# The first expert stage by place: three tiles of 384 rows per expert instead of 39 tiles of 256

## The chip, the cores and the metric

One core of one Trainium2 chip runs the whole program. The time is what one execution takes on the device, in microseconds (us); of several executions the median is given. The engines have short names: PE is TensorE's matmuls and PEld its weight loads, DVE is VectorE, ACT ScalarE, POOL GpSimd, SP the SyncE queue that issues most transfers.

## What is computed

The program is a network of two layers. Layer 0 is a Mamba block and a mixture of eight experts, layer 1 a correlation mixer and another mixture of eight experts. The change is in layer 0's experts. Of the reference, what matters there (x is 4096 tokens of 256 values, H is 1024):

```python
gates = jax.nn.softmax(xf @ Wg.T, axis=-1)
topw, topi = jax.lax.top_k(gates, K)              # K = 2
C = int(round(K * T * CAP_RATIO / E))             # 1075
e_ord = topi.T.reshape(-1)
...
within = cnt < C                                  # cnt: place in the expert's queue
buf = jnp.zeros((E, C + 1, D), xf.dtype).at[e_ord, pos].add(x_disp)[:, :C]
h = jax.nn.gelu(jnp.einsum('ecd,edh->ech', buf, W1) + b1[:, None, :], approximate=False)
y = jnp.einsum('ech,ehd->ecd', h, W2) + b2[:, None, :]
...
out = jnp.einsum('tk,tkd->td', cw, y_tk)
```

So each of the 8192 pairs of a token and one of its two experts takes a place in that expert's queue; places from 1075 on are dropped. Layer 1's experts have no such limit.

## The kernel before

`program` runs eight stages one after the other: `setup`, `mamba`, `route` 0, `experts` 0, `mixer`, `route` 1, `experts` 1, `last`. Within a stage each engine has its own list of instructions, and semaphores order them; a stage ends on all engines before the next begins.

`route` gives every pair a slot. Its VectorE part is a chain in which each instruction waits for the one before (`link`). It counts the pairs of each expert, rounds each count up to tiles of `TS` = 256 rows, and lays the experts' tiles end to end. From that come the first slot of each expert (`base`) and, for each of the `NTILES` = 39 tiles, the expert that it belongs to (`keep["owner"]`). 39 tiles are enough for any distribution. Then one-hot rows of the slot's tile (`tile_id`, half of them on GpSimd, half on VectorE) and of its lane (`lane_hot`) go through TensorE, which turns them into `keep["source"]`: the token of each slot. `keep["get"]` is the way back.

`experts` always runs all 39 tiles. For tile `t`:

- SP reads the tile's owner and loads that expert's w1 (L904), b1 (L907), w2 (L910) and b2 (L919), 2 MB in all, into one of two sets of buffers.
- GpSimd gathers the tile's rows, two gathers of 128 (L932).
- ScalarE copies w1 (L946) and w2 (L950) to a rounded float32r (`HI`), and VectorE subtracts that from the original (L998, L1002) for the remainder (`LO`). The same split is made of the transposed rows xT (L956, L1006) and of the hidden values (L977, L1022). A product is then three matmuls, HI x HI, HI x LO and LO x HI (`product`, L1042).
- TensorE has three steps. `turn(t)` transposes the rows (four transposes, L1052). `up(t)` makes the hidden values in eight blocks of 128, 48 matmuls of 256 columns. `down(t)` makes the result, two blocks of rows, 48 matmuls of 256 columns. They run in the order `up(t)`, `turn(t + 1)`, `down(t - 1)`.
- ScalarE applies Gelu to each block (L971), VectorE adds b2 (L1013), and ScalarE's queue stores the result of the tile two back (L960).

The blocks of `up` stand in four PSUM banks of two blocks each, so a block waits for the Gelu of the same block of the tile before. The first tiles and the last are written out; the others run in a loop (`Fori`) with two tiles to a turn. `experts` 1 is the same function.

Of the kernel before, what the change touches and what calls it, by code (L numbers as in the profile page):

```python
# [9 lines left out]

# [670 lines left out]
def route(nc, io, keep, ly):  # L681


    with ExitStack() as ctx:
# [64 lines left out]
        def _(dve):  # L749
# [48 lines left out]
            link(V.tensor_scalar(cnt[:, :], inc[:, :, K * NT - 1], cap, None, ALU.min))  # L798

            link(V.tensor_tensor(cmp[:, :, :], wide(cnt[:, :], MAXT), iota[:, E:E + MAXT].unsqueeze(1).to_broadcast([P, E, MAXT]), ALU.is_gt))  # L800
            link(V.tensor_reduce(nt[:, :], cmp[:, :, :], AX.X, ALU.add))
            link(V.memset(base[:, :], 1.0))
            link(V.tensor_tensor_scan(end[:, :], base[:, :], nt[:, :], 0.0, ALU.mult, ALU.add))
            link(V.tensor_tensor(base[:, :], end[:, :], nt[:, :], ALU.subtract))
            link(V.tensor_scalar(base[:, :], base[:, :], float(TS), None, ALU.mult))
            tiles = iota[:, 24:24 + NTILES].unsqueeze(2).to_broadcast([P, NTILES, E])
            link(V.tensor_tensor(own[:, :, :], end[:, :].unsqueeze(1).to_broadcast([P, NTILES, E]), tiles, ALU.is_le))
            link(V.tensor_reduce(ownf[:, :], own[:, :, :], AX.X, ALU.add))
            link(V.tensor_scalar(keep["owner"][:, :], ownf[:, :], float(E - 1), None, ALU.min))
# [884 lines left out]
```

## Time and profile before

| | us |
|---|---|
| median of 3 runs | 3185.28 (3177.76 to 3185.59) |
| the profiled execution, as timed | 3186.91 |
| its span, first to last instruction | 3184.8 |
| granted TensorE clock, mean of the span | 0.916 |

| engine | busy us | share of the span |
|---|---|---|
| PE | 2639.6 | 83% |
| PEld | 1742.4 | 55% |
| DVE | 2397.0 | 75% |
| ACT | 1512.7 | 47% |
| POOL | 1050.1 | 33% |

These shares are means over stages with different limits. The profile's 40 slices of 79.6 us show this: Mamba fills VectorE up to the 16th slice, the first expert stage lies in slices 17 to 23, the mixer in 23 to 33, the second expert stage in 33 to 39. What the change is worth has to be read from the stage it touches. Transfers: 432 MB in all, of which `ex_w` (the expert weights, 1 MB each) is 156 issues over both expert stages.

### The profile page before, as it was taken

The numbers are of one execution on the slowest core, as the hardware profiler recorded it, in microseconds if no ns is written. First come the engines' busy times: TensorE is split into PE (matmuls) and PEld (weight loads), VectorE is DVE, ScalarE is ACT, GpSimd is POOL, SyncE is SP. The second block draws the span as 40 slices with busy tenths as digits, with TensorE's granted clock in tenths as the row PEclk, the third lists the DMA queues.
The fourth block names the chain that finished last, engine by engine and source line by source line (L and its number), as shares of the span: only waits on it lengthen the run. The fifth ranks groups of instructions, "written<-read, shape, count | busy, mean of one in ns | idle before, by whom it ended". The sixth has DMA issues, their size and how long they took to land. (4 is left out here: it accounts for less than half of the span.)

```text
span 3184.8 us, 36282 instructions
## 1 busy us (share of the span) xinstructions
PE 2639.6 (83%) x12216; PEld 1742.4 (55%) x12216; DVE 2397.0 (75%) x2227; ACT 1512.7 (47%) x2276; POOL 1050.1 (33%) x625
## 2 busy tenths in 40 slices
PE   5889899898988664799999459989898659999970
PEld 2334344343433222799999324444444349999970
DVE  1399999999999996677777277979777566777754
ACT  1554554555554431588888212222311117888850
...
GB/s 108 54 133 146 133 150 158 130 152 126 156 136 145 151 129 50 183 242 237 228 233 218 177 27 27 28 65 27 40 0 40 13 91 212 239 238 230 233 156 190
DMA packets 285784, 432.33 MB, mean 136 GB/s; under 512 B 28592, under 2 KB 186544, under 8 KB 285696
## 3 DMA queue, kind: packets, MB, share of 16 engines
...
## 5 line engine op out<-in xcount | busy, mean ns | idle before, releaser
L552 POOL TENSOR_TENSOR mam_w<-mam_w,mam_bc 128x1024 f32<-128x1024 f32 x256 | 601.6, 2350 | 578.2 <-DVE mam_wp L463 578.2
L469 DVE TENSOR_TENSOR_SCAN mam_w<-mam_dA,mam_wp 128x1024 f32<-128x1024 f32 x256 | 585.5, 2287 | 41.0 <-ACT mam_dA L361 11.0
L581 PE MATMUL mam_yacc<-mam_w,keep_ident 128*128 128x512 f32 x1024 | 510.6, 624 | 110.0 <-POOL mam_w L552 108.9
L1509 PE MATMUL mix_bank<-mix_prod,keep_ident 128*128 128x512 f32 x1024 | 470.2, 618 | 75.9 <-DVE mix_prod L1390 40.5
L1042 PE MATMUL ex_hp<-ex_xTs,ex_w1s 128*128 128x256 f32 x3744 | 462.2, 283 | 11.2 <-issue 7.8
L1042 PEld LDWEIGHTS ex_hp<-ex_xTs,ex_w1s 128*128 128x128 f32 x3744 | 454.3, 191 | 12.4 <-issue 8.2
L1042 PE MATMUL ex_yp<-ex_w2s,ex_hids 128*128 128x256 f32 x3744 | 459.3, 282 | 0.7 <-DVE ex_w2s L1002 0.7
L1042 PEld LDWEIGHTS ex_yp<-ex_w2s,ex_hids 128*128 128x128 f32 x3744 | 445.4, 189 | 1.1 <-DVE ex_w2s L1002 1.1
L932 POOL DMA_INDIRECT ex_xin<-s_h,keep_source x156 | 195.6, 1254 | 676.3 <-PE ex_tp L1052 646.8
L581 PEld LDWEIGHTS mam_yacc<-mam_w,keep_ident 128*128 128x128 f32 x1024 | 191.0, 196 | 387.8 <-POOL mam_w L552 194.7
L361 ACT ACTIVATE mam_dA<-mam_delta,mam_a_neg 128x511 f32<-128x511 f32 x512 | 332.5, 711 | 142.3 <-DVE mam_w L469 138.4
L1509 PEld LDWEIGHTS mix_bank<-mix_prod,keep_ident 128*128 128x128 f32 x1024 | 201.2, 199 | 329.3 <-issue 254.4
L463 DVE TENSOR_TENSOR mam_wp<-mam_du,mam_bc 128x1024 f32<-128x1024 f32 x256 | 331.5, 1295 | 19.9 <-issue 2.2
L971 ACT ACTIVATE ex_hid<-ex_hp,ex_b 128x256 f32<-128x256 f32 x624 | 257.9, 464 | 153.5 <-PE ex_hp L1042 153.5
L1022 DVE TENSOR_TENSOR ex_hids<-ex_hid,ex_hids 128x512 fp32r<-128x512 f32 x312 | 208.6, 689 | 113.1 <-ACT ex_hids L977 113.1
L998 DVE TENSOR_TENSOR ex_w1s<-ex_w,ex_w1s 128x2048 fp32r<-128x2048 f32 x78 | 178.8, 2293 | 102.8 <-ACT ex_w1s L946 102.8
L623 PE MATMUL mam_fb<-mam_xs,mam_w_conv 128*128 128x512 f32 x512 | 238.7, 592 | 3.5 <-ACT mam_raw L367 3.5
L1002 DVE TENSOR_TENSOR ex_w2s<-ex_w,ex_w2s 128x2048 fp32r<-128x2048 f32 x78 | 178.8, 2292 | 77.9 <-ACT ex_w2s L950 77.9
...
L977 ACT ACTIVATE ex_hids<-ex_hid 128x512 fp32r<-128x512 f32 x312 | 197.4, 633 | 14.3
L946 ACT ACTIVATE ex_w1s<-ex_w 128x2048 fp32r<-128x2048 f32 x78 | 148.2, 1900 | 90.2 <-DMA ex_b<-in_b 90.2
L725 POOL TENSOR_SCALAR rt_tile_id<-keep_iota,rt_tile 128x78 fp32r<-128x78 f32 x64 | 43.2, 686 | 389.9 <-DVE rt_tile L827 389.9
(224 smaller groups left out, 2789.0 us busy)
## 6 DMA issues: line engine op xcount, KB each, us to landing
ex_w<-in_w SPq DMA_DIRECT2D x156, 1024.0 KB, 6.1
mam_bc<-s_bc SPq DMA_DIRECT2D x256, 512.0 KB, 4.8
...
```

The lines of the kernel that those rows point to most:

```text
L361: ins = nc.scalar.activation(dA[q % 4][:, m, 1:], delta[par][:, m0 + m, 1:], ACT.Exp, scale=a_neg[:, m0 + m, n:n + 1])
L463: nc.vector.tensor_tensor(wp[:, :, :], du[par][:, m0:m0 + 2, :], bn, ALU.mult).then_inc(bu_ok.sem, 1)
L469: nc.vector.tensor_tensor_scan(w[q % 4][:, :, :].rearrange("p m t -> p (m t)"), dA[q % 4][:, :, :].rearrange("p m t -> p (m t)"), wp[:, :, ...
L552: nc.gpsimd.tensor_tensor(w[q % 4][:, :, :], w[q % 4][:, :, :], cn, ALU.mult).then_inc(hc_ok.sem, 1)
L581: ins = nc.tensor.matmul(yacc[:, m, :], ident[:, :], w[q % 4][:, m, :], start=False, stop=(q % NS == NS - 1))
L623: ins = nc.tensor.matmul(bank[kind, i][0:rows, :], todo[n][0], todo[n][1], start=(n == 0), stop=(n == len(todo) - 1))
L932: pool.indirect_dma_start(xin[t % 2][:, s, :], None, io[f"h{ly}"], bass.IndirectOffsetOnAxis(ap=keep["source"][:, c:c + 1], axis=0)).then_ ...
L971: ins = nc.scalar.activation(hid[par][:, 2 * i + m, :], hp[i][:, m, :], ACT.Gelu, bias=b1[par][:, 2 * i + m:2 * i + m + 1])
L977: nc.scalar.activation(hids[par][:, HI, 2 * i:2 * i + 2, :], hid[par][:, 2 * i:2 * i + 2, :], ACT.Copy).then_inc(h_hi.sem, 1)
L1022: V.tensor_tensor(hids[par][:, LO, 2 * i:2 * i + 2, :], hid[par][:, 2 * i:2 * i + 2, :], hids[par][:, HI, 2 * i:2 * i + 2, :].bitcast(F32) ...
L1042: mm = nc.tensor.matmul(out, a(i), b(j), start=(n == 0), stop=(n == 3 * len(terms) - 1))
L1509: mm = nc.tensor.matmul(bank[:, b0 + i, :], ident[:, :], prod[n % 4][:, 512 * i:512 * (i + 1)], start=a, stop=z)
```

## The change

Layer 0's experts get a function of their own, `experts_by_place`; layer 1 keeps `experts`. Each expert owns three tiles of 384 rows at fixed places (3 x 384 = 1152 is at least 1075), so there are 24 tiles and 9,216 slots where there were 39 and 9,984. With fixed places, `route` 0 needs neither counts nor owners: `base` is an expert's number times 1152. Weights are loaded and split once per expert, three tiles long.

A tile has three blocks of 128 rows. `up` has 48 matmuls of 384 columns, `turn` six transposes, `down` 72 matmuls of 256 columns. PSUM changes with it: `hp` is four banks of one block each, `tp` and `yp` are single where they were double; `hid` is single too. The loop has six tiles (two experts) to a turn and three turns.

```diff
+BLOCKS0 = 3
+TS0 = BLOCKS0 * P
+ROUNDS0 = (CAP + TS0 - 1) // TS0
+TILES0 = E * ROUNDS0
...
-        tile_id = r.sb("tile_id", [P, K * NT, SLOTS // P], F32R)
+        slots = SLOTS0 if ly == 0 else SLOTS
+        COLS = slots // P
+        tile_id = r.sb("tile_id", [P, K * NT, COLS], F32R)
...
+            if ly == 0:
+
+                link(V.tensor_scalar(base[:, :], iota[:, 0:E], -float(ROUNDS0 * TS0), float(E * ROUNDS0 * TS0), ALU.mult, ALU.add))
+            else:
+                link(V.tensor_scalar(cnt[:, :], inc[:, :, K * NT - 1], cap, None, ALU.min))
...
+def experts_by_place(nc, io, keep):
...
+        hid = r.sb("hid", [P, MH, R])
+        hids = [r.sb(f"hids{i}", [P, 2, MH, R], F32R) for i in range(2)]
...
+        tp = r.ps("tp", [P, KD, 512])
+        hp = [r.ps(f"hp{i}", [P, 512]) for i in range(4)]
+        yp = r.ps("yp", [P, 4, D])
...
+            for m in range(ROUNDS0):
+                body(tile(None, m))
+            with eng.Fori(0, (NT0 - 2 * ROUNDS0) // TURN) as i:
+                for m in range(ROUNDS0, ROUNDS0 + TURN):
+                    body(tile(i, m))
+            for m in range(NT0 - ROUNDS0, NT0):
+                body(tile(None, m))
...
+        @block.sync
...
+                if later(t, 2 * ROUNDS0):
+                    sp.wait_ge(w1_lo.sem, w1_lo.at(e - 2))
+                sp.dma_start(w1[wb][:, :, :], one(W1, e).rearrange("o (k p) h -> (o p) k h", p=P)).then_inc(w1_in[wb].sem, 16)
...
+                if later(t, 2 * ROUNDS0):
+                    sp.wait_ge(y_ok.sem, y_ok.at(t.n - ROUNDS0 - 1))
+                sp.dma_start(b2[wb][:, :], one(B2, e).to_broadcast([P, D])).then_inc(w2_in[wb].sem, 16)
...
+        @block.gpsimd
...
+            for n in range(NT0):
+                t = tile(None, n)
+                if n >= 2:
+                    pool.wait_ge(turned.sem, turned.at(n - 2))
+                for s in range(SB):
...
+        @block.scalar
...
+            def body(t):
+                if not later(t):
+                    hi_w1(t)
+                    hi_x(t)
+                    hi_w2(t)
+                if later(t):
+                    act.wait_ge(h_lo.sem, h_lo.at(t.n - 1))
+                for m in range(MH):
+                    act.wait_ge(h_mm.sem, h_mm.at(t.n, m + 1))
+                    nc.scalar.activation(hid[:, m, :], hp[m % 4][:, 0:R], ACT.Gelu, bias=b1[t.wb][:, m:m + 1]).then_inc(h_ok.sem, 1)
+                    if m % 2:
...
+                        nc.scalar.activation(hids[t.par][:, HI, m - 1:m + 1, :], hid[:, m - 1:m + 1, :], ACT.Copy).then_inc(h_hi.sem, 1)
+                if not final(t):
+                    hi_x(after(t))
+                if t.place == 1 and not last_expert(t):
+                    hi_w1(after(t, ROUNDS0 - 1))
+                if t.place == 2 and not last_expert(t):
+                    hi_w2(after(t))
+                if later(t):
+                    store(after(t, -1))
...
+        @block.vector
...
+                if not final(t):
+                    lo_x(after(t))
+                if t.place == 1 and not last_expert(t):
+                    lo_w1(after(t, ROUNDS0 - 1))
+                if t.place == 2 and not last_expert(t):
+                    lo_w2(after(t))
+                if later(t):
+                    out(after(t, -1))
...
+        @block.tensor
...
+            def up(t):
+                if t.place == 0:
+                    pe.wait_ge(w1_lo.sem, w1_lo.at(t.e))
+                pe.wait_ge(x_lo.sem, x_lo.at(t.n))
+                for m in range(MH):
+                    if m >= 4:
+                        pe.wait_ge(h_ok.sem, h_ok.at(t.n, m - 3))
+                    elif later(t):
+                        pe.wait_ge(h_ok.sem, h_ok.at(t.n - 1, m + 5))
...
+            def down(t):
+                if t.place == 0:
+                    pe.wait_ge(w2_lo.sem, w2_lo.at(t.e))
+                if later(t):
+                    pe.wait_ge(y_ok.sem, y_ok.at(t.n - 1))
+                pe.wait_ge(h_lo.sem, h_lo.at(t.n))
...
-                  lambda: experts(nc, io, keep, 0), lambda: mixer(nc, io, keep), lambda: route(nc, io, keep, 1),
+                  lambda: experts_by_place(nc, io, keep), lambda: mixer(nc, io, keep), lambda: route(nc, io, keep, 1),
```

How the instructions stand now, at three places. First TensorE, one tile near the end of the stage, before: four banks `hp` filled twelve matmuls at a time, then the transposes into `tp`, then `down` into `yp`.

```order
L1042 MATMUL ex0_hp0<-ex0_xTs1,ex0_w1s_1 128x256 x12
L1042 MATMUL ex0_hp1<-ex0_xTs1,ex0_w1s_1 128x256 x12
L1042 MATMUL ex0_hp2<-ex0_xTs1,ex0_w1s_1 128x256 x12
L1042 MATMUL ex0_hp3<-ex0_xTs1,ex0_w1s_1 128x256 x12
L1052 MATMUL ex0_tp0<-keep_ident,ex0_xin0 128x128 x4
L1042 MATMUL ex0_yp0<-ex0_w2s_0,ex0_hids0 128x256 x48
```

And one tile (the third) after:

```order
L1320 MATMUL ex0_hp0<-ex0_xTs0,ex0_w1s_0 128x384 x6
L1320 MATMUL ex0_hp1<-ex0_xTs0,ex0_w1s_0 128x384 x6
L1320 MATMUL ex0_hp2<-ex0_xTs0,ex0_w1s_0 128x384 x6
L1320 MATMUL ex0_hp3<-ex0_xTs0,ex0_w1s_0 128x384 x6
L1320 MATMUL ex0_hp0<-ex0_xTs0,ex0_w1s_0 128x384 x6
L1320 MATMUL ex0_hp1<-ex0_xTs0,ex0_w1s_0 128x384 x6
L1320 MATMUL ex0_hp2<-ex0_xTs0,ex0_w1s_0 128x384 x6
L1320 MATMUL ex0_hp3<-ex0_xTs0,ex0_w1s_0 128x384 x6
L1330 MATMUL ex0_tp<-keep_ident,ex0_xin1 128x128 x6
L1320 MATMUL ex0_yp<-ex0_w2s_0,ex0_hids1 128x256 x72
```

Each bank now comes twice in an `up`, six matmuls at a time; the single rows are wider in `up` and more in `down`.

Second ScalarE, one tile before: `hid` is the Gelu's result, `hids` the rounded copy, `w1s` and `w2s` the weights' splits, `s_ybuf0` the store.

```order
L971 ACTIVATE ex0_hid0<-ex0_hp0,ex0_b1_0 128x256 x2
L977 ACTIVATE ex0_hids0<-ex0_hid0 128x512
L946 ACTIVATE ex0_w1s_1<-ex0_w1_1 128x2048
L971 ACTIVATE ex0_hid0<-ex0_hp1,ex0_b1_0 128x256 x2
L977 ACTIVATE ex0_hids0<-ex0_hid0 128x512
L971 ACTIVATE ex0_hid0<-ex0_hp2,ex0_b1_0 128x256 x2
L977 ACTIVATE ex0_hids0<-ex0_hid0 128x512
L971 ACTIVATE ex0_hid0<-ex0_hp3,ex0_b1_0 128x256 x2
L977 ACTIVATE ex0_hids0<-ex0_hid0 128x512
L956 ACTIVATE ex0_xTs1<-ex0_tp1 128x512
L960 DMA s_ybuf0<-ex0_y0 128x2x256
L950 ACTIVATE ex0_w2s_0<-ex0_w2_0 128x2048
```

And after, the last three quarters of the third tile:

```order
L1248 ACTIVATE ex0_hid<-ex0_hp2,ex0_b1_0 128x384
L1248 ACTIVATE ex0_hid<-ex0_hp3,ex0_b1_0 128x384
L1253 ACTIVATE ex0_hids0<-ex0_hid 128x768
L1248 ACTIVATE ex0_hid<-ex0_hp0,ex0_b1_0 128x384
L1248 ACTIVATE ex0_hid<-ex0_hp1,ex0_b1_0 128x384
L1253 ACTIVATE ex0_hids0<-ex0_hid 128x768
L1248 ACTIVATE ex0_hid<-ex0_hp2,ex0_b1_0 128x384
L1248 ACTIVATE ex0_hid<-ex0_hp3,ex0_b1_0 128x384
L1253 ACTIVATE ex0_hids0<-ex0_hid 128x768
L1232 ACTIVATE ex0_xTs1<-ex0_tp 128x768
L1226 ACTIVATE ex0_w2s_1<-ex0_w2_1 128x2048
L1237 DMA s_ybuf0<-ex0_y1 128x3x256
```

The split of w1 has left this tile and that of w2 stands here as the one of three tiles that has it; the store is the last row of the tile and is of the tile just ahead, where it was of the one two back and stood ahead of the split.

Third VectorE in the first routing, before, from the ranks on (`rt_rank`):

```order
L796 TENSOR_TENSOR rt_rank<-rt_pre_p,rt_tot 128x512
L798 TENSOR_SCALAR rt_cnt<-rt_inc 128x8
L800 TENSOR_TENSOR rt_cmp<-rt_cnt,keep_iota 128x128
L801 TENSOR_REDUCE rt_nt<-rt_cmp 128x8
L802 MEMSET rt_base 128x8
L803 SCALAR_TENSOR_TENSOR rt_end<-rt_base,rt_nt 128x8
L804 TENSOR_TENSOR rt_base<-rt_end,rt_nt 128x8
L805 TENSOR_SCALAR rt_base<-rt_base 128x8
L807 TENSOR_TENSOR rt_own<-rt_end,keep_iota 128x312
L808 TENSOR_REDUCE rt_ownf<-rt_own 128x39
L809 TENSOR_SCALAR keep_owner<-rt_ownf 128x39
L811 TENSOR_TENSOR rt_tot<-rt_rank,rt_hot 128x512
```

And after:

```order
L807 TENSOR_TENSOR rt_rank<-rt_pre_p,rt_tot 128x512
L811 TENSOR_SCALAR rt_base<-keep_iota 128x8
L826 TENSOR_TENSOR rt_tot<-rt_rank,rt_hot 128x512
L827 TENSOR_REDUCE rt_rk<-rt_tot 128x64
L828 TENSOR_TENSOR rt_tot<-rt_hot,rt_base 128x512
```

The ten rows from `rt_cnt` to `keep_owner` have become one.

## Rows read from the trace of the kernel before

**Rows 1.** Windows: us; busy PE, PEld, DVE, ACT, POOL, PEclk, DMA, GB/s

```profile
1326.00:1500.00 174.00, 174.00 (x1489) 174.00 (x1489) 124.21 (x119) 142.53 (x224) 38.43 (x30) 1.00 0.70 233
```

**Rows 2.** Timeline of one tile: start us, us, engine, line, what [idle <-releaser]

```profile
1502.49 5.82 PE L1042 MATMUL ex_hp<-ex_xTs,ex_w1s 128*128 128x256 f32 x48
...
1508.15 0.60 PE L1052 MATMUL ex_tp<-keep_ident,ex_xin 128*128 128x128 f32 x4
...
1508.50 5.90 PE L1042 MATMUL ex_yp<-ex_w2s,ex_hids 128*128 128x256 f32 x48
...
1514.24 5.82 PE L1042 MATMUL ex_hp<-ex_xTs,ex_w1s 128*128 128x256 f32 x48
```

**Rows 3.** Waits of the stage 1290 to 1770 us: total us, times, longest

```profile
ACT ex_hid L971 <- PE ex_hp L1042: 76.2, 39, 2.9
...
PE ex_hp L1042 <- issue: 4.2, 1, 4.2
```

**Rows 4.** Costliest groups, all of the program: busy us, mean ns, idle before

```profile
L1042 PE MATMUL ex_hp<-ex_xTs,ex_w1s 128*128 128x256 f32 x3744 | 462.2, 283 | 11.2 <-issue 7.8 <-DVE ex_xTs L1006 3.4
...
L971 ACT ACTIVATE ex_hid<-ex_hp,ex_b 128x256 f32<-128x256 f32 x624 | 257.9, 464 | 153.5 <-PE ex_hp L1042 153.5
...
L1022 DVE TENSOR_TENSOR ex_hids<-ex_hid,ex_hids 128x512 fp32r<-128x512 f32 x312 | 208.6, 689 | 113.1 <-ACT ex_hids L977 113.1
...
L977 ACT ACTIVATE ex_hids<-ex_hid 128x512 fp32r<-128x512 f32 x312 | 197.4, 633 | 14.3
...
L998 DVE TENSOR_TENSOR ex_w1s<-ex_w,ex_w1s 128x2048 fp32r<-128x2048 f32 x78 | 178.8, 2293 | 102.8 <-ACT ex_w1s L946 102.8
...
L946 ACT ACTIVATE ex_w1s<-ex_w 128x2048 fp32r<-128x2048 f32 x78 | 148.2, 1900 | 90.2 <-DMA ex_b<-in_b 90.2
```

**Rows 5.** Windows (clock after POOL) of stage start, mixer and routing

```profile
1301.00:1304.00 3.00, 2.78 (x13) 2.81 (x14) 0.07 (x1) 0.26 (x1) 1.24 (x2) 0.50 1.05 365
...
1823.39:1839.00 15.61, 15.45 (x48) 8.74 (x46) 6.26 (x13) 0.00 (x0) 0.00 (x0) 1.00 0.00 1
...
1266.50:1272.00 5.50, 4.42 (x15) 3.63 (x15) 5.46 (x27) 0.00 (x0) 5.46 (x8) 0.50 0.01 3
```

**Rows 6.** Timeline, spacing of matmuls and weight loads: stage start, routing, mixer

```profile
1301.22 3.07 PE L1042 MATMUL ex_hp<-ex_xTs,ex_w1s 128*128 128x256 f32 x13 [1.90 <-DVE ex_xTs L1006]
...
1268.98 0.50 PEld L739 LDWEIGHTS rt_source_p<-rt_tile_id,rt_lane_hot 128*128 128x128 f32 x2 [0.31 <-DVE rt_lane_hot L832]
...
1822.33 1.05 PEld L1490 LDWEIGHTS mix_bank<-mix_w_qkv,mix_hT 128*128 128x128 f32 x5 [0.24 <-issue]
1823.63 0.19 PEld L1490 LDWEIGHTS mix_bank<-mix_w_qkv,mix_hT 128*128 128x128 f32 x1 [0.24 <-issue]
```

**Rows 7.** Timeline of TensorE around the stage's first stall

```profile
1308.25 0.60 PE L1052 MATMUL ex_tp<-keep_ident,ex_xin 128*128 128x128 f32 x4
...
1313.07 8.01 PE L1042 MATMUL ex_hp<-ex_xTs,ex_w1s 128*128 128x256 f32 x48 [4.22 <-issue]
```

**Rows 8.** Timeline of the first routing, VectorE's chain and GpSimd's one-hot rows

```profile
1257.44 0.17 DVE L798 TENSOR_SCALAR rt_cnt<-rt_inc 128x8 f32<-128x8 f32 x1
...
1260.28 0.69 DVE L811 TENSOR_TENSOR rt_tot<-rt_rank,rt_hot 128x512 f32<-128x512 f32 x1
...
1266.54 21.59 POOL L725 TENSOR_SCALAR rt_tile_id<-keep_iota,rt_tile 128x78 fp32r<-128x78 f32 x32 [29.82 <-DVE rt_tile L827]
```

**Rows 9.** Timeline of the first gathers and the first transposes

```profile
1292.20 0.95 POOL L932 DMA_INDIRECT ex_xin<-s_h,keep_source  x1 [0.30 <-issue]
...
1293.45 0.95 POOL L932 DMA_INDIRECT ex_xin<-s_h,keep_source  x1 [0.30 <-issue]
...
1298.21 1.12 PE L1052 MATMUL ex_tp<-keep_ident,ex_xin 128*128 128x128 f32 x4 [9.53 <-DMA ex_xin<-s_h,keep_source]
```

**Rows 10.** DMA queues, 640 to 950 us (Mamba): only instruction row

```profile
q14 instruction: 10, 0.08, 0.1%
```

**Rows 11.** DMA queues, 1360 to 1740 us: only instruction row

```profile
q14 instruction: 1, 0.01, 0.0%
```

More of the change, by code:

```diff
@@ L11 @@
+from collections import namedtuple
 from contextlib import ExitStack
@@ L43 @@
 UNITS = 2 * NS
+Place = namedtuple("Place", "n e par wb place m i")
 class Signal:
@@ L724, in _ @@
             for c in by_pool:
-                nc.gpsimd.tensor_scalar(tile_id[:, c, :], iota[:, P:P + SLOTS // P], tile[:, c:c + 1], iota[:, 64 + c:65 + c],
+                nc.gpsimd.tensor_scalar(tile_id[:, c, :], iota[:, P:P + COLS], tile[:, c:c + 1], iota[:, 64 + c:65 + c],
                                         ALU.is_equal, ALU.mult).then_inc(ids_ok.sem, 1)
@@ L797, in _ @@
             cap = float(CAP if ly == 0 else T)
[L798 to L809, printed above, removed]
+            if ly == 0:
+                link(V.tensor_scalar(base[:, :], iota[:, 0:E], -float(ROUNDS0 * TS0), float(E * ROUNDS0 * TS0), ALU.mult, ALU.add))
+            else:
+                link(V.tensor_scalar(cnt[:, :], inc[:, :, K * NT - 1], cap, None, ALU.min))
+                link(V.tensor_tensor(cmp[:, :, :], wide(cnt[:, :], MAXT), iota[:, E:E + MAXT].unsqueeze(1).to_broadcast([P, E, MAXT]), ALU.is_gt))
+                link(V.tensor_reduce(nt[:, :], cmp[:, :, :], AX.X, ALU.add))
+                link(V.memset(base[:, :], 1.0))
+                link(V.tensor_tensor_scan(end[:, :], base[:, :], nt[:, :], 0.0, ALU.mult, ALU.add))
+                link(V.tensor_tensor(base[:, :], end[:, :], nt[:, :], ALU.subtract))
+                link(V.tensor_scalar(base[:, :], base[:, :], float(TS), None, ALU.mult))
+                tiles = iota[:, 24:24 + NTILES].unsqueeze(2).to_broadcast([P, NTILES, E])
+                link(V.tensor_tensor(own[:, :, :], end[:, :].unsqueeze(1).to_broadcast([P, NTILES, E]), tiles, ALU.is_le))
+                link(V.tensor_reduce(ownf[:, :], own[:, :, :], AX.X, ALU.add))
+                link(V.tensor_scalar(keep["owner"][:, :], ownf[:, :], float(E - 1), None, ALU.min))
             hotc = hot[:, :, :, :].rearrange("p e k j -> p e (k j)")
@@ L820, in _ @@
             link(V.tensor_copy(keep["get"][:, :], slot[:, :]))
-            link(V.tensor_scalar(inside[:, :], inside[:, :], -float(SLOTS), float(SLOTS), ALU.mult, ALU.add))
+            link(V.tensor_scalar(inside[:, :], inside[:, :], -float(slots), float(slots), ALU.mult, ALU.add))
             link(V.tensor_tensor(put[:, :], inside[:, :], slot[:, :], ALU.add))
@@ L830, in _ @@
                 if c not in by_pool:
[L831 removed]
+                    V.tensor_scalar(tile_id[:, c, :], iota[:, P:P + COLS], tile[:, c:c + 1], iota[:, 64 + c:65 + c], ALU.is_equal, ALU.mult)
                 V.tensor_scalar(lane_hot[:, c, :], iota[:, P:2 * P], lane[:, c:c + 1], None, ALU.is_equal).then_inc(one_hot.sem, 1)
             dve.wait_ge(source_mm.sem, 1)
[L834 removed]
+            link(V.tensor_copy(keep["source"][:, 0:COLS], source_p[:, :]))
 def experts(nc, io, keep, ly):
```

160 lines of the change are left out of this document (156 added, 4 removed).

## The prediction

> **What bounds the kernel now.** I read the windows first, to see whether one engine fills the first expert stage. It runs from about 1301 to 1767 us, and in its middle, 174 us long, TensorE is busy for all 174.00 us at a granted clock of 1.00, that is 2.4 GHz, while ScalarE has 142.53 us and VectorE 124.21 us of work [rows 1]. The timeline of one tile says what that time is made of: `up` is 48 matmuls in 5.82 us, `turn` four transposes in 0.60, `down` 48 matmuls in 5.90, and the next `up` begins 1514.24 - 1502.49 = 11.75 us after the last one [rows 2]. Each overlaps its neighbour by the drain of its last matmul. The waits come third: over the whole stage ScalarE waits for TensorE 39 times (76.2 us), and TensorE's largest wait for anything is one of 4.2 us at the start [rows 3]. So the stage is 39 tiles x 11.75 = 458.3 us of gapless TensorE, plus a start and an end. The weights' transfers and splits, which the change cuts from 39 to 8 per stage, end no wait in the middle. Cutting them is worth nothing by itself. What counts is how many matmuls run and how long one holds the array.
>
> **The price of a matmul.** In `up`, 48 matmuls of 256 columns in 5.82 us, with the last one's drain taken off (0.28 us, its mean duration [rows 4]), are 5.54/47 = 0.118 us apart. 256 columns at 2.4 GHz are 0.107 us, so 0.011 us of each is not columns. At the stage's start the clock is 0.50 (1.2 GHz) and 13 matmuls take 3.07 us [rows 5, 6], so at most 0.236 us each, drain and all; 256 columns at 1.2 GHz are 0.213, so there nearly all of it is columns, one per cycle. What the 0.011 is, the routing shows: at the same low clock [rows 5] two weight loads in a row, each for a matmul of 78 columns, take 0.50 us [rows 6], though 78 columns are 0.065. A weight load has a floor of its own; at full clock it cannot exceed 0.118 us, and I take it to be just that. Beyond it, time should go by columns: in the mixer, at clock 1.00 [rows 5], plain float32 loads stand 0.19 + 0.24 = 0.43 us apart where the matmul has 512 columns and (1.05 - 0.19)/4 = 0.215 where it has 256 (L1490 changes between the two) [rows 6], twice for twice.
> A matmul of 384 columns is not in this trace. From below it cannot beat its columns, 384/2.4 GHz = 0.160 us; from above, 1.5 x 0.118 = 0.177. I take 0.163, near the lower end, since the row at the low clock and the mixer's go by columns.
>
> **The steady part.** After the change a tile is 48 x 0.163 = 7.82 us of `up`, six transposes at 0.11 ((0.60 - 0.28)/3) = 0.66, and 72 matmuls of 256 columns, 72 x 0.118 = 8.50: 16.98 us. 24 tiles are 407.5 us against 458.3: **-50.7 us**. Two things make it: padding falls from 9,984 rows to 9,216 (7.7%, some 35 us), and in `up` the floor of the weight load is spread over 384 columns instead of 256 (some 16 us).
>
> Is TensorE still the slowest? ScalarE: an ACTIVATE of 512 elements takes 0.633 us and one of 2048 takes 1.900 [rows 4], 0.83 ns an element. Eight Gelus of 384, at 257.9/624 = 0.41 [rows 4] plus 0.11, 0.52 each, are 4.2 us; four copies of 768 at 0.84, 3.4; the copy of xT 0.8; the two weight copies 3.8/3 = 1.3 per tile: 9.6 us of 16.98. VectorE by the same way (0.689 and 2.293 us, 1.04 ns an element [rows 4]): 4 x 0.96 + 0.96 + 0.96 + 4.6/3 = 7.3 us. Both have more room than now. GpSimd issues three gathers per tile instead of two, 1.25 us apart [rows 9], released two tiles ahead. Of the weights, SP issues w1 of the next-but-one expert once its buffer is split, a whole expert (51 us) ahead; the last bias it issues waits for `y_ok`, behind which only the next expert's loads queue.
>
> Two waits are new. `up` now has four banks of one block each, so block 4 waits for the Gelu of block 0 of the same tile (before, for the tile before). And ScalarE's `store(t-1)` waits for the add of the tile whose `down` has just ended; behind it stand the Gelus of the next tile. By the durations above, the add ends some 1.2 us into the next `up`, and the first Gelu at 2.2 us; block 4 wants its bank at 4 x 6 x 0.163 = 3.9 us. Then a pair of blocks costs ScalarE 2 x 0.52 + 0.84 plus two waits, about 2.0 us, and TensorE 1.96; Gelu 3 ends near 5.3 us, block 7 wants it at 6.8. Margin 1.5 us: priced at 0. `up` of the next tile needs the split of its xT, some 3.7 us after `up` ends, under a `down` of 8.5 us: 0.
>
> **Start, end and routing.** The routing's linked chain loses ten VectorE instructions, from 1257.44 to 1260.28 us [rows 8], and gains one of 128x8 (0.2 us): -2.6. tile_id has 72 columns for 78: between 0 and 21.59 x 6/78 = 1.7 us of the GpSimd loop [rows 8]; VectorE runs nearly as long beside it, so 0.5. Sum **-3.1**.
> The first tile needs its third gather, 1.25 us later, two more transposes at the low clock (0.28 each, from 1.12 us for four [rows 9]) and wider splits (0.2 + 0.3): **+2.3**. SP no longer reads the owners ahead of its loads; the weights' split is not what `up` waits for last, so 0.
> In tile 0 nothing hides the split of tile 1: TensorE stands from 1308.85 to 1313.07 us, 4.2 us, and then the clock is low again (8.01 us for an `up` of 5.82) [rows 7]. ScalarE, which TensorE waits for there, puts a weight split of 1.9 us between the Gelus of tile 0; the change moves it to a later tile, while the last Gelu, copy and split get some 0.6 us wider: **-1.3**. (The split of w2 now stands ahead of the first Gelu, beside `up`'s own first block and the table load.) I keep the second slow `up`. It may go (-2.2) or the stall stay as long (+1.3).
> At the end the add and the store are half as long again: **+0.6** with 0.3 for each, scaled from the add of 0.689 us.
>
> Sum: -50.7 - 3.1 + 2.3 - 1.3 + 0.6 = -52.2. The profiled execution took 3186.9 us (span 3184.8 and 2.1 around it), 1.6 above the median of 3185.3. From that median: **3133 us**. (A measurement of this kernel can tell some 0.3%, 10 us, from no change.)
>
> **The rivals.**
> *The 384-column matmul costs in proportion* (0.177 us): each tile 48 x 0.014 = 0.67 us longer, 24 tiles 16 us: 3149. For it: 0.118 is itself above its columns and I have no float32r row of another width at full clock. Against: the row at the low clock, where the extra nearly vanishes.
> *The loop's jump back.* TensorE's loop body grows from two tiles to six, and the stage jumps back twice (three turns). If code has to be fetched at a jump, TensorE stands. In the trace, TensorE's instruction fetches (queue 8) are missing from two long stretches within loops: 310 us of the Mamba loop [rows 10] and 380 us of this stage [rows 11], where only queue 14 fetched. So loops of that size stay in place; six tiles, some 1,580 instructions by the program's order, are more than either. A jump that misses would cost between one gather's way (about 5 us, from 1293.15 issued to 1298.21 used [rows 9]) and the 6.4 us of the first stall with its slow `up`: two of them 10 to 13 us: 3143 to 3146.
> The Trainium skill speaks against the change here: Runtime: NRT & Kernel Launch, section Instruction fetch mechanics, says that a taken branch whose target lies outside the two-page window forces a fetch before execution goes on. By it this rival would hold; the trace disagrees so far, since neither loop above was fetched again at its jumps.
> *Slower: ScalarE sets the pace inside `up`.* If the Gelus start so late (behind `store`) that TensorE stands in every tile, each stop has the price of the one that the trace shows, 4.2 us and an `up` 2.2 us longer as the clock falls [rows 7]: 6.4 x 22 tiles = 141 us, less 52: 3274. It turns slower than before at 2.6 us lost per tile, which needs the first Gelu 4 us later than reckoned. For it: the ring is shorter and the store is new ahead of the Gelus. Against: 9.6 us of work in 17.
> *The change doesn't do what it says*, the fewer tiles bringing no time: it could only be if something other than TensorE held the 11.75 us. The windows exclude it nearly.
>
> **How the numbers follow.** Forecast 72%; proportional columns 14%; the jumps, or small waits in `up` of the same size, 9%; slower 3%; no gain 2%. The likeliest's time is 3133. Downward the range takes the 0.160 price (-3), the first stall's better end (-2) and the 7.5 us by which the runs shown lie below their median: 3119. Upward it takes the proportional price: 3150; beyond lie the slower rival and no gain, 5%, and the tails. Faster by over 0.3%: 0.95; within 0.3%: 0.02; slower: 0.03.
>
> **What would show it.** Matmuls of 384 columns 0.160 to 0.166 us apart; a tile every 17 us; TensorE busy throughout the stage's middle at clock 1.00; the stage about 415 us long from its first `up` to its last matmul instead of 466; ScalarE still waiting for TensorE in every tile. Wrong would be a wait of `up` for a Gelu of the same tile, a gap at the loop's jump, a granted clock under 1.00 in the middle, or ScalarE without waits.

## The result and the profile after

The changed kernel takes 3136.1 us (median of 4 runs, 3129.0 to 3137.0), the kernel before 3185.4 (4 runs, 3177.8 to 3187.1): a ratio of 0.9848, 95% interval 0.9835 to 0.9860. Forecast were 3133 us and a range of 3119 to 3150. The profiled execution took 3135.8 us, its span 3134.0, which is 50.8 less than before.

The window that answers [rows 1], with the same columns:

```profile
1326.00:1500.00 174.00, 174.00 (x1284) 173.68 (x1283) 74.41 (x69) 95.69 (x138) 31.70 (x32) 1.00 0.27 89
```

TensorE is still busy for the whole 174 us at a granted clock of 1.00 (2.4 GHz), while VectorE fell from 124 to 74 us, ScalarE from 143 to 96 and the transfers from 233 to 89 GB/s. One tile of the timeline (start us, us, engine, line, what), for [rows 2]:

```profile
1349.06 8.48 PE L1320 MATMUL ex_hp<-ex_xTs,ex_w1s 128*128 128x384 f32 x48
1357.38 0.82 PE L1330 MATMUL ex_tp<-keep_ident,ex_xin 128*128 128x128 f32 x6
1357.95 8.42 PE L1320 MATMUL ex_yp<-ex_w2s,ex_hids 128*128 128x256 f32 x72
1366.21 8.48 PE L1320 MATMUL ex_hp<-ex_xTs,ex_w1s 128*128 128x384 f32 x48
```

A tile every 17.15 us: 8.32 to the transposes, 0.57 to `down`, 8.26 to the next `up`. All waits of TensorE in the stage, and ScalarE's two largest for a Gelu (total us, times, longest), for [rows 3]:

```profile
PE ex_tp L1330 <- DMA ex_xin<-s_h,keep_source: 12.7, 1, 12.7
PE ex_hp L1320 <- DVE ex_xTs L1282: 4.7, 2, 2.7
PE ex_yp L1320 <- DVE ex_y L1289: 1.1, 1, 1.1
...
ACT ex_hid L1248 <- DVE ex_y L1289: 147.4, 20, 8.5
...
ACT ex_hid L1248 <- PE ex_hp L1320: 25.4, 39, 7.0
```

So TensorE waits four times, all in the first two tiles and the last; ScalarE waits longest in `store`, in 20 of the 24 tiles, for VectorE's add behind `down`. By the timelines' first and last records, the 50.8 us lie here:

| stretch | before | after | difference | forecast |
|---|---|---|---|---|
| routing's first instruction to `keep_source` | 44.39 | 39.82 | -4.6 | -3.1 |
| from there to the first `up` | 12.50 | 16.17 | +3.7 | +2.3 |
| first `up` to the end of the last matmul | 465.6 | 419.5 | -46.1 | -51.7 |
| ahead of the routing, and behind the stage | | | -1.2, -2.6 | 0, +0.3 |

The forecast's -51.7 are its tiles, first stall and wider last add. The last row is code that the change does not touch; behind the stage it took 1409.9 to 1418.6 us in the profiles of this study. So 3.8 of the 50.8 us lie where nothing was changed.

### The profile page after: what moved, and what is told of

The parts are those of the page before. It is cut to its first block and busy times, and to the rows that moved or that the text cites. A ratio compares the mean times of both kernels' runs of the same rounds, so it can differ in the third digit from the quotient of the medians.

```text
span 3134.0 us, 33022 instructions
## 1 busy us (share of the span) xinstructions
PE 2594.6 (83%) x11340; PEld 1697.5 (54%) x11340; DVE 2238.5 (71%) x2066; ACT 1361.9 (43%) x2019; POOL 1026.5 (33%) x619
## 5 line engine op out<-in xcount | busy, mean ns | idle before, releaser
L1057 PE MATMUL ex_hp<-ex_xTs,ex_w1s 128*128 128x256 f32 x1872 | 231.4, 283 | 6.0 <-issue 3.7
L1057 PEld LDWEIGHTS ex_hp<-ex_xTs,ex_w1s 128*128 128x128 f32 x1872 | 227.4, 191 | 6.6 <-issue 4.0
L1057 PE MATMUL ex_yp<-ex_w2s,ex_hids 128*128 128x256 f32 x1872 | 229.5, 282 | 0.3 <-DVE ex_w2s L1017 0.3
L1057 PEld LDWEIGHTS ex_yp<-ex_w2s,ex_hids 128*128 128x128 f32 x1872 | 222.5, 189 | 0.5 <-DVE ex_w2s L1017 0.5
L1320 PE MATMUL ex_hp<-ex_xTs,ex_w1s 128*128 128x384 f32 x1152 | 207.3, 340 | 4.7 <-DVE ex_xTs L1282 4.7
L947 POOL DMA_INDIRECT ex_xin<-s_h,keep_source x78 | 98.0, 1256 | 338.5 <-PE ex_tp L1067 323.8
L1320 PEld LDWEIGHTS ex_hp<-ex_xTs,ex_w1s 128*128 128x128 f32 x1152 | 202.1, 191 | 5.3 <-DVE ex_xTs L1282 3.0
L1320 PE MATMUL ex_yp<-ex_w2s,ex_hids 128*128 128x256 f32 x1728 | 202.4, 278 | 1.1 <-DVE ex_y L1289 1.1
L1320 PEld LDWEIGHTS ex_yp<-ex_w2s,ex_hids 128*128 128x128 f32 x1728 | 198.3, 188 | 1.4 <-DVE ex_y L1289 1.4
L1299 DVE TENSOR_TENSOR ex_hids<-ex_hid,ex_hids 128x768 fp32r<-128x768 f32 x96 | 92.0, 958 | 144.7 <-ACT ex_hids L1253 144.7
L1248 ACT ACTIVATE ex_hid<-ex_hp,ex_b 128x384 f32<-128x384 f32 x192 | 106.0, 573 | 174.9 <-DVE ex_y L1289 147.4
L1211 POOL DMA_INDIRECT ex_xin<-s_h,keep_source x72 | 76.2, 1059 | 295.1 <-PE ex_tp L1330 277.5
```

Source lines behind the costliest of these rows:

```text
L947: pool.indirect_dma_start(xin[t % 2][:, s, :], None, io[f"h{ly}"], bass.IndirectOffsetOnAxis(ap=keep["source"][:, c:c + 1], axis=0)).then_ ...
L1057: mm = nc.tensor.matmul(out, a(i), b(j), start=(n == 0), stop=(n == 3 * len(terms) - 1))
L1248: nc.scalar.activation(hid[:, m, :], hp[m % 4][:, 0:R], ACT.Gelu, bias=b1[t.wb][:, m:m + 1]).then_inc(h_ok.sem, 1)
L1320: mm = nc.tensor.matmul(out, a(i), b(j), start=(n == 0), stop=(n == 3 * len(terms) - 1))
```

## The experiments

**Is it the weights?** Theory A: the stage is TensorE's array time, and what counts is how many matmuls run at what price. Rival B: the gain is that weights are loaded and split once per expert. Three kernels tell them apart. The first splits (and loads) them for every tile again:

```diff
-            return Place(n, e, m % 2, (m // ROUNDS0) % 2, m % ROUNDS0, m, i)
+            return Place(n, e, m % 2, m % 2, m % ROUNDS0, m, i)
...
+                if not final(t):
+                    hi_w1(after(t))
                 if later(t):
                     store(after(t, -1))
+                if not final(t):
+                    hi_w2(after(t))
```

> The changed kernel with one part undone: weights are loaded and split again for every tile of 384 rows (24 times instead of 8). Theory A (the stage is TensorE's array time; loads and splits end no wait): ScalarE has 9.6 - 1.3 + 3.8 = 12.1 us of work per tile of 17.15 us, VectorE 7.3 - 1.5 + 4.6 = 10.4, so the tile stays 17.15 us and the time 3136 us, within 5. Theory B (the gain comes from loading and splitting once): two thirds of the removed loads are back, so at least half of the 49 us is lost, 3160 us or more. Theory C (the loads and splits do not end waits, but their traffic slows each 256-column matmul from 0.113 to 0.118 us): 24 x 72 x 0.0045 = 8 us back, 3144 us, and `down` 8.75 us instead of 8.42.

It took 3257.3 us, ratio 1.0244 (1.0226 to 1.0263): 121 us more than the changed kernel. A's 3136 failed. B's "3160 us or more" holds by its letter, but B can take back at most the gain of 49 us, and this kernel is 72 us slower than the one before. Its timeline, TensorE and ScalarE of one tile:

```profile
1427.00 4.33 PE L1315 MATMUL ex_hp<-ex_xTs,ex_w1s 128*128 128x384 f32 x24
...
1432.22 1.91 ACT L1221 ACTIVATE ex_w2s<-ex_w 128x2048 fp32r<-128x2048 f32 x1 [9.89 <-DMA ex_b<-in_b]
1434.03 1.03 ACT L1243 ACTIVATE ex_hid<-ex_hp,ex_b 128x384 f32<-128x384 f32 x2
...
1434.65 5.83 PE L1315 MATMUL ex_hp<-ex_xTs,ex_w1s 128*128 128x384 f32 x24 [3.33 <-ACT ex_hid L1243]
```

The load of b2 waits on SP for the add of a tile, and the next w1, b1 and w2 queue behind it; so w2 comes late, its copy stands on ScalarE ahead of the Gelus, and block 4 of `up` waits 3.3 us for the Gelu of block 0, after which the granted clock falls (a mean of 0.74 in the 5.83 us behind it). That is my order, not the amount of work: ScalarE has only 89 us of work in the 174. So I put the order of before back (b2 of the tile before behind w2; w2 split after the Gelus of its own tile):

```diff
-                if not final(t):
-                    hi_w2(after(t))
+                hi_w2(t)
+                if later(t):
+                    store(after(t, -1))
```

> The changed kernel with weights loaded and split for every tile of 384 rows, as in the first run of that kind, but with the loads and splits in the order of the kernel before: SP issues w1, b1 and w2 of a tile ahead of b2 of the tile before it (in the first run the wait of b2 for the result's buffer held the next w1, b1 and w2 behind it on SP, and ScalarE's copy of w2 stood ahead of the Gelus), and w2 is split after the Gelus of its own tile. Theory A (TensorE's array time; loads and splits hidden): a tile of 17.15 us, 3136 us within 5. Theory B (the once-per-expert loads and splits are the gain): 3160 us or more, with TensorE waiting in every tile.

3135.6 us, 0.9848 (0.9832 to 0.9864): the changed kernel's own time, with the same window:

```profile
1326.00:1500.00 174.00, 174.00 (x1284) 173.68 (x1283) 103.32 (x83) 120.52 (x153) 32.11 (x33) 1.00 0.55 175
```

25 us more of ScalarE, 29 of VectorE and twice the traffic cost nothing. And the other way round, in the kernel before:

```diff
+        def fresh(t):
+            return ly == 1 or (isinstance(t, int) and t < 2)
...
-                hi_w2(t, par, rd)
+                if fresh(t):
+                    hi_w2(t, par, rd)
```

> The kernel before, where the first expert stage loads and splits weights for its first two tiles only and uses these for all 39 (the weights of the other 37 are left out, so most of its experts' result is of the wrong expert). Theory A: nothing waits for the weights, 39 x 11.75 us stays, 3185 us within 5. Theory B: 3150 us or less. Theory C (the splits' traffic slows the 256-column matmul): all of them fall from 0.118 to 0.113 us apart, 39 x 96 x 0.0045 = 17 us, 3168 us.

3180.1 us, 0.9997 (0.9987 to 1.0008), tiles still 11.76 us apart (the next `up` begins at 1515.27):

```profile
1503.51 5.82 PE L1056 MATMUL ex_hp<-ex_xTs,ex_w1s 128*128 128x256 f32 x48
...
1509.53 5.90 PE L1056 MATMUL ex_yp<-ex_w2s,ex_hids 128*128 128x256 f32 x48
```

B has fallen, and so has C: `down` stays at 0.113 us in the changed kernel with all the splits put back (8.42 us, as without them), and at 0.118 in the kernel before without them.

**Padding and width, and the jump.** Fixed places and weights once per expert, but tiles of 256 rows, five to an expert:

```diff
-BLOCKS0 = 3
+BLOCKS0 = 2
...
-                if t.place == 2 and not last_expert(t):
+                if t.place == ROUNDS0 - 1 and not last_expert(t):
```

> The changed kernel with five tiles of 256 rows per expert (1280 rows, 40 tiles) instead of three of 384: fixed places and weights once per expert stay, the less padding and the wide `up` go. Theory A: 40 tiles at the 11.75 us of before are 470 us against 458, so slower than before, 3185 - 2 + 12 = 3195 us; if all its 256-column matmuls are 0.113 us apart (as `down` of the changed kernel) a tile is 11.3 us, 453 us in all, and the time 3178. Theory B (the gain comes from the weights): it keeps the gain, 3150 us or less.

3201.2 us, 1.0066 (1.0048 to 1.0084): slower than before, by A's sign, and 6 more than its 3195. The tiles are 11.76 us apart, except at two places:

```profile
1460.74 5.82 PE L1320 MATMUL ex_hp<-ex_xTs,ex_w1s 128*128 128x256 f32 x48
1466.40 0.60 PE L1330 MATMUL ex_tp<-keep_ident,ex_xin 128*128 128x128 f32 x4
1466.76 5.90 PE L1320 MATMUL ex_yp<-ex_w2s,ex_hids 128*128 128x256 f32 x48
1476.35 7.46 PE L1320 MATMUL ex_hp<-ex_xTs,ex_w1s 128*128 128x256 f32 x48 [3.69 <-issue]
...
1600.20 7.44 PE L1320 MATMUL ex_hp<-ex_xTs,ex_w1s 128*128 128x256 f32 x48 [4.53 <-issue]
```

These are the two jumps back of the loop, which has ten tiles here. The code transfers of 1380 to 1700 us, in this kernel and then in the changed one (issues, MB, share):

```profile
q8 instruction: 25, 0.41, 0.5%
```

```profile
q8 instruction: 7, 0.11, 0.1%
```

TensorE's six-tile loop (1,587 instructions) is fetched in its first turn and then stays (no q8 transfer from 1450 to 1660 us); the ten-tile loop (2,121) is fetched all the time and stands at each jump. With TensorE's tiles written out, so that nothing jumps:

```diff
-            tiles(pe, body)
+            for m in range(NT0):
+                body(tile(None, m))
```

> The kernel with five tiles of 256 rows per expert, whose TensorE loop of ten tiles (1000 matmuls with their weight loads, 2,121 instructions by the program's order; the changed kernel's loop has 1,587) stood still at both of its jumps back: `up` began 3.85 and 4.67 us late and took 7.45 us instead of 5.82, 11.8 us in all, while 16 KB pieces of code came in through the whole loop. Here TensorE's forty tiles are written out, so it never jumps in the stage; the other engines keep their loops. If the jump back to code that is no longer held costs that time: both gaps go, 3201 - 12 = 3189 us, although TensorE has four times the code. If the amount of code costs it (fetching itself holds TensorE): the gaps spread or grow, 3201 us or more.

3188.6 us, 1.0021 (1.0008 to 1.0034). Both gaps are gone; its fetches run on under the matmuls (29 of q8 from 1330 to 1750 us). So it is the jump that costs, not the amount of code: some 6 us each. The gap is there at 2,121 instructions and not at 1,587; where between them it begins, no run shows. The Trainium skill (Runtime: NRT & Kernel Launch, Instruction fetch mechanics) gives TensorE's instruction memory as 2048 instructions; the two loops lie on either side of that. The Trainium skill's sentence there that a branch out of a two-page window stalls (a page there is 256 instructions) does not agree with the changed kernel, whose loop is six such pages long and jumps for nothing.

**The price of a matmul.** A kernel of its own, TensorE alone, each matmul with its own weights:

```diff
+            for n in (512, 448, 384, 360, 320, 256, 192, 128):
+                up(n)
```

> A kernel of its own that computes nothing of the network (zeros go out): TensorE alone runs series of 48 matmuls, each with its own weight load, of 512, 448, 384, 360, 320, 256, 192 and 128 columns, down and up again; then the tiles of before (48 x 256 columns, 4 transposes, 48 x 256) six times, of the changed kernel (48 x 384, 6, 72 x 256) and of a 360-row version four times each, without any other engine at work; then the same with a pause ahead of series; then the same tiles with ScalarE and VectorE splitting 2048-element buffers beside them. If a weight load is a floor (the prediction's theory), widths above 256 cost their columns alone (512: 0.213, 384: 0.160 to 0.163) and 256, 192 and 128 the same 0.118 or 0.113. If each matmul costs columns plus a constant: 0.013 above the columns at every width (512: 0.227, 384: 0.173, 256: 0.120, 128: 0.067). If in proportion: 512 0.231, 128 0.058. And the 0.113 or 0.118 of 256 columns: if traffic decides it, 0.113 in the quiet series and 0.118 in the busy ones; if the order of widths or a pause decides, the same in both.

The groups by shape of three stretches (busy us, mean ns of one):

```profile
L170 PE MATMUL pt_hp<-pt_xTs,pt_w1s 128*128 128x448 f32 x48 | 9.9, 365 | 0.0
L170 PE MATMUL pt_hp<-pt_xTs,pt_w1s 128*128 128x384 f32 x48 | 8.5, 334 | 0.0
```

```profile
L170 PE MATMUL pt_hp<-pt_xTs,pt_w1s 128*128 128x320 f32 x48 | 7.2, 309 | 0.0
L170 PE MATMUL pt_hp<-pt_xTs,pt_w1s 128*128 128x256 f32 x48 | 5.9, 283 | 0.0
L170 PE MATMUL pt_hp<-pt_xTs,pt_w1s 128*128 128x192 f32 x48 | 5.5, 274 | 0.0
```

```profile
L170 PE MATMUL pt_hp<-pt_xTs,pt_w1s 128*128 128x128 f32 x48 | 5.5, 274 | 0.0
```

With the last one's drain taken off and divided by 47: 0.203, 0.174, 0.147, 0.120, 0.111 and 0.111 us. Columns at 2.4 GHz are 0.187, 0.160, 0.133, 0.107, 0.080 and 0.053. From 256 columns up a matmul here costs its columns plus 0.013 to 0.016 (in other series of this run 448 columns took 0.207 and 360 took 0.160 to 0.165); 192 and 128 columns both cost 0.111. A floor exists, but 256 columns do not lie on it. With ScalarE and VectorE splitting beside it, `up` and `down` of 256 columns kept 5.92 and 5.99 us. The whole tile of the changed kernel takes TensorE 17.61 us here, with no other engine at work: the network's 17.15 is TensorE's own time, and only `down`'s 0.120 instead of 0.113 lies between the two. Where the network's 0.113 and 0.118 come from, I looked for in the operands' addresses:

```diff
+PAIRS = [(0, 0), (0, 8), (8, 0), (8, 8), (16, 0), (16, 16), (8, 24), (24, 8), (4, 4), (2, 2), (0, 0)]
```

> A kernel of its own that computes nothing of the network (zeros go out). TensorE alone runs the tile of the changed kernel (48 x 384 columns, 6 transposes, 72 x 256) twice, the tile of before (48 x 256, 4, 48 x 256) twice and one of 360 columns, for eleven pairs of start addresses of the operands (bytes beyond a multiple of 64, weights / moving rows): 0/0, 0/32, 32/0, 32/32, 64/0, 64/64, 32/96, 96/32, 16/16, 8/8, 0/0. In the pitch run all operands began at a multiple of 64 and the 256-column matmul took 0.120 us; in the network's kernels they begin 32 bytes beyond one and it takes 0.113 or 0.118. If the address decides: 0.120 at 0/0, 64/0 and 64/64, and 0.113 to 0.118 at 32/32, 32/96 and 96/32, and one of 0/32 and 32/0 tells whose address it is. If something else of those kernels decides (their semaphores, their other engines' DMA traffic): 0.120 for every pair. In both cases 384 columns stay at 0.173 us.

At 0/0 `up` of 256 columns took 5.92 us, as above. It stayed there at 32/32, the fourth pair (the diff counts in elements of 4 bytes), and the network's prices appear at 64/0, the fifth, both of them:

```profile
350.01 5.92 PE L148 MATMUL pt_hp<-pt_xTs,pt_w1s 128*128 128x256 f32 x48
...
431.68 5.90 PE L148 MATMUL pt_yp<-pt_w2s,pt_hids 128*128 128x256 f32 x48
437.42 5.82 PE L148 MATMUL pt_hp<-pt_xTs,pt_w1s 128*128 128x256 f32 x48
...
443.43 5.73 PE L148 MATMUL pt_yp<-pt_w2s,pt_hids 128*128 128x256 f32 x48
```

5.90 and 5.73 for the same 48 matmuls are 0.118 and 0.113 behind a first step of 0.2. So a multiple of 64 bytes is not what counts. What the pairs show is a distance: moved alike (0/0, 32/32, 64/64) the operands keep 0.120, and 64 bytes apart (64/0, 32/96, 96/32) they take 0.118 or 0.113. 32 bytes apart the steps are uneven (`up` 5.78 and 5.84 us), and so they are at 16/16, which the distance does not explain. The test in the network:

```diff
         HI, LO = 0, 1
+        r.sb("shift", [P, 8])
```

> The changed kernel with 32 bytes left free at the start of the expert stage's buffers, so that all operands of its matmuls begin at a multiple of 64 bytes instead of 32 beyond one; nothing else differs. If the address sets the price of a 256-column matmul as in the address run (0/0: 0.120 us, against 0.113 or 0.118 at 32/32), `down` goes from 0.113 to 0.120: 24 x 72 x 0.0067 = 11.6 us, `up` stays at 0.173, a tile 17.63 us, the time 3148. If the address matters only in the bare loop: 3136.

3135.2 us, 0.9854 (0.9837 to 0.9870). `down` takes 8.43 and 8.73 us by turns, tile after tile (0.113 and 0.118), never 0.120:

```profile
1339.71 8.43 PE L1321 MATMUL ex_yp<-ex_w2s,ex_hids 128*128 128x256 f32 x72
...
1356.88 8.73 PE L1321 MATMUL ex_yp<-ex_w2s,ex_hids 128*128 128x256 f32 x72
```

So the theory of the multiple of 64 falls in the network too. The distance is not tested by it, for the shift moves all operands alike. By the program's order of buffers they lie 64 bytes apart (beyond multiples of 128), before, after and in this run: two `b1` of 32 bytes each stand between the weights' buffers and those of xT and the hidden values, and every other buffer there is a multiple of 128 bytes. That fits the 0.113 and 0.118, but it is worked out and not measured (no trace gives an address), and no kernel of the network with the distance 0 was run. Between 0.113 and 0.118 lie 72 x 0.0045 = 0.33 us a tile, 8 us a stage at most; why a row of matmuls settles at one or the other stays open.

**Narrower tiles.** 1075 rows need only 3 x 360.

```diff
-TS0 = BLOCKS0 * P
+BP0 = 120
+TS0 = BLOCKS0 * BP0
```

> The changed kernel with blocks of 120 rows, so tiles of 360 (3 x 360 = 1080 is at least 1075) instead of 384; slots and tokens are found with a division by 120. If a matmul costs its columns plus a constant (384: 0.160 + 0.013 = 0.173 us), 360 columns are 0.150 + 0.013 = 0.163: 48 x 0.010 = 0.48 us per tile, 24 tiles 11.5 us: 3124 us, a tile every 16.65 us. If a weight load is the floor of the 256-column matmul in `down`, 120 loaded columns instead of 128 take it from 0.113 to 0.107 as well: 72 x 0.006 x 24 = 11 us more: 3113. If the 384-column price is a step that 360 does not leave: 3136.

3127.1 us, 0.9834 (0.9817 to 0.9850). Two tiles of its timeline:

```profile
1332.60 8.04 PE L1328 MATMUL ex_hp<-ex_xTs,ex_w1s 128*128 128x360 f32 x48
1340.48 0.78 PE L1338 MATMUL ex_tp<-keep_ident,ex_xin 120*128 120x120 f32 x6
1341.02 8.79 PE L1328 MATMUL ex_yp<-ex_w2s,ex_hids 128*120 128x256 f32 x72
1349.65 8.05 PE L1328 MATMUL ex_hp<-ex_xTs,ex_w1s 128*128 128x360 f32 x48
...
1366.66 8.04 PE L1328 MATMUL ex_hp<-ex_xTs,ex_w1s 128*128 128x360 f32 x48
```

`up` gives 0.44 us, nearly what its columns say (48 x 0.010 = 0.48); `down` takes 0.35 back. A tile every 17.03 us, 0.12 less than the changed kernel, 3 us in all. To get `down` back I kept the blocks at 128, 128 and 104 rows in places of 384:

```diff
+USED0 = 360
+ROUNDS0 = (CAP + USED0 - 1) // USED0
...
-                    mm = product(hp[m % 4][:, 0:R], [(lambda s, k=k: w1s[t.wb][:, s, k, m * P:(m + 1) * P],
+                    mm = product(hp[m % 4][:, 0:U], [(lambda s, k=k: w1s[t.wb][:, s, k, m * P:(m + 1) * P],
```

> A tile of 360 rows again, but as blocks of 128, 128 and 104 rows in places of 384, so that every operand keeps the address of the changed kernel (32 bytes beyond a multiple of 64) and a weight load in `down` has 128 columns; in the first 360-row kernel the blocks of 120 rows put the operands by turns at 0 and at 32 bytes and `down` cost 0.118 to 0.119 instead of 0.113. By the address run's row for 32/32 `up` costs 0.166 instead of 0.173 (48 x 0.007 x 24 = 8 us less); if `down` comes back to 0.113, a tile is 16.8 us and the time 3128 (routing has four small VectorE steps more, 0.8 us); if `down` stays at 0.118 or 0.119, 8 to 10 us more, 3137.

3130.9 us, 0.9846 (0.9832 to 0.9859): `up` 0.1666, `down` 0.118 (the second case), a tile every 17.13 us. (The row that I called 32/32 there, 0.166, is that of 64/0.) The last try fills TensorE's waits at the start of the first 360-row kernel:

```diff
+                    fill(24)
                     turn(t)
+                    fill(14)
```

> The 360-row kernel in blocks of 120 with TensorE kept at work where it only waits at the stage's start: 24 transposes of the unit matrix into an unused part of PSUM once w1 has landed, 14 after the first `turn`, 16 after the second. If the slow first two `up` (10.29 and 9.71 us at a mean clock under 1.00 instead of 8.04) come from TensorE's idle time ahead of them: both fall towards 8.04, 3.9 us less, 3123 us, with the stage's first `up` beginning no later than before (1300.4). If the added transposes change nothing of the clock: 3127; if they delay the first `turn`: 3128 to 3130.

```profile
1302.28 8.14 PE L1328 MATMUL ex_hp<-ex_xTs,ex_w1s 128*128 128x360 f32 x48
...
1313.66 8.16 PE L1328 MATMUL ex_hp<-ex_xTs,ex_w1s 128*128 128x360 f32 x48 [0.88 <-DVE ex_xTs L1290]
```

Both first `up` fell to 8.1 us at a granted clock of 1.00, from 10.29 and 9.71 at 0.77 and 0.82. The first `up` begins 17.0 us behind `keep_source` instead of 16.0 (0.6 of that because the first rows come later, the rest behind the 14 added transposes); from `keep_source` to the last matmul's end the stage took 429.7 us instead of 432.4 (the changed kernel: 435.7). The whole kernel took 3131.8, 0.9835 (0.9813 to 0.9857), where the 360-row kernel took 3127.1: 3 us of a stage drown in what the rest varies. Both kernels are well below before, but their intervals overlap the changed kernel's; that they beat it is shown, in one execution each, for the stage and not for the time.

**ScalarE's margin.** Extra copies ahead of the first Gelu:

```diff
+                if later(t, ROUNDS0) and t.place != 1:
+                    w = 8 if t.place == 0 else 24
+                    nc.scalar.activation(junk[t.place // 2][:, 0:w, :], ...
```

> The changed kernel with extra work on ScalarE ahead of the first Gelu: a copy of 1024 elements (about 1.05 us) in every first tile of an expert, none in the second, a copy of 3072 elements (about 2.75 us) in the third (from the second expert on). By the prediction ScalarE has a margin of 1.5 us before block 4 of `up` waits for the Gelu of block 0: tiles with 1.05 us more stay at 17.15 us, tiles with 2.75 us more take 1.25 us longer, 18.4 us, in which `up` waits for a Gelu of its own tile; 7 such tiles make the time 9 us longer, 3145. If there is no such margin (something else already held `up`), both kinds lengthen by the whole copy: 7 x (1.05 + 2.75) = 27 us, 3163. If the margin is much larger: 3136.

3143.1 us in one execution. From the third tile of an expert on:

```profile
1383.52 4.33 PE L1325 MATMUL ex_hp<-ex_xTs,ex_w1s 128*128 128x384 f32 x24
1388.72 4.44 PE L1325 MATMUL ex_hp<-ex_xTs,ex_w1s 128*128 128x384 f32 x24 [0.88 <-ACT ex_hid L1253]
...
1401.84 8.48 PE L1325 MATMUL ex_hp<-ex_xTs,ex_w1s 128*128 128x384 f32 x48
1410.16 0.82 PE L1335 MATMUL ex_tp<-keep_ident,ex_xin 128*128 128x128 f32 x6
...
1418.99 8.48 PE L1325 MATMUL ex_hp<-ex_xTs,ex_w1s 128*128 128x384 f32 x48
```

The copy of 2.77 us lengthens its tile by 18.32 - 17.15 = 1.17, so the margin is 1.6 us; the tile with 1.05 more stays at 17.15.

## Why the forecast held, step by step

- **TensorE bounds the stage, and the weights' loads are worth nothing by themselves: right.** Shown from both sides, by loading for every tile after (3135.6) and for two tiles before (3180.1).
- **The tile, 16.98 us: it is 17.15**, by two misses that nearly cancel, and that they cancel is luck. `up` is 8.32 instead of 7.82, since 384 columns cost 0.173 and not 0.163, outside the 0.160 to 0.166 named as its sign: the step that failed is that a weight load has a floor, with 0.118 taken "to be just that". The floor is 0.111, below what 256 columns cost, and 0.013 comes on top of 384 columns. The row at the low clock misled: there 384 columns do cost their columns alone (0.320 us apart in the first `up`, 384/1.2 GHz), but that does not carry over to the full clock. The routing's row could not tell a floor either: its two weight loads in 0.50 us follow two one-hot rows that VectorE made in 0.50 us. `down` is 8.26 instead of 8.50 (0.113, not 0.118), which no row had promised; with 0.118 a tile would be 17.47 us, as every other one of the shifted kernel is, and the time some 3144 us. 24 x 0.17 = 4.1 us of the stage's shortfall.
- **The source of the gain.** -46.7 us for 24 tiles against 39. Some 31 us are columns: all tiles together have 884,736 in `up` and `down` instead of 958,464, at 2.4 GHz. As forecast the rest is what a matmul costs beyond its columns, but not by the spreading of a floor: some 6 us are that `up` pays its extra for 1,152 matmuls instead of 1,872, and some 10 that `down` fell to its lower price and has 1,728 matmuls instead of 1,872.
- **Proportional columns** (0.177): refuted, by 0.227 for 512 columns where it gives 0.231 and 0.111 for 128 where it gives 0.058, though 0.173 lies nearer to it than to my value.
- **The jump back:** did not happen in this kernel (its tiles are 17.15 apart from the third on), but the mechanism is real, and the price borrowed for it from a gather's way and the first stall came out: 3.85 + 1.6 and 4.67 + 1.6 us in the ten-tile loop, 11.8 against 10 to 13.
- **ScalarE sets the pace:** not here; the 1.6 us measured are block 4's margin (the forecast had the first Gelu at 2.2 us and block 4's need at 3.9), not the 1.5 priced for block 7, which was not measured. The first reload run shows a rival of that kind come true, with the Gelus late behind a weight copy and not behind `store`: 121 us over 22 waits, 5.5 us each where I had priced 6.4.
- **Routing** -4.6 instead of -3.1. The chain is right (`rank` to the next 512-wide step 0.93 us instead of 3.57, -2.6); tile_id was sized wrongly, at 0.5 where its upper bound came true:

```profile
1262.52 19.86 POOL L736 TENSOR_SCALAR rt_tile_id<-keep_iota,rt_tile 128x72 fp32r<-128x72 f32 x32 [26.95 <-DVE rt_tile L842]
```

- **Start** +3.7 instead of +2.3. The third gather is issued 4.7 us after `keep_source`, 1.25 later than the second was before, as forecast; but its rows are used 7.9 us after that, where the second's were used 6.0 us after its issue (1292.20 to 1298.21 in [rows 9]). I had counted its issue, not its way:

```profile
1287.73 0.95 POOL L1211 DMA_INDIRECT ex_xin<-s_h,keep_source  x1 [0.30 <-issue]
...
1295.65 1.54 PE L1330 MATMUL ex_tp<-keep_ident,ex_xin 128*128 128x128 f32 x6 [12.69 <-DMA ex_xin<-s_h,keep_source]
```

This wait for the first rows, 9.5 us before [rows 9], was TensorE's largest in the stage, and not the one of 4.2 us.
- **First stall** 2.75 us instead of 4.2, forecast 2.9, and the second `up` slow as kept:

```profile
1299.17 10.48 PE L1320 MATMUL ex_hp<-ex_xTs,ex_w1s 128*128 128x384 f32 x48 [1.98 <-DVE ex_xTs L1282]
1309.49 0.82 PE L1330 MATMUL ex_tp<-keep_ident,ex_xin 128*128 128x128 f32 x6
1313.06 10.18 PE L1320 MATMUL ex_hp<-ex_xTs,ex_w1s 128*128 128x384 f32 x48 [2.75 <-DVE ex_xTs L1282]
```

- **End:** the last `down` waits 1.15 us for the add of the tile before it, since `yp` is single; I had priced only the wider add and store.
- **The range's lower end** is 3120 by its own terms (3133 - 3 - 2 - 7.5), not 3119.
